# First attention of a four-part transformer kernel: PSUM banks of score and max products, and the beat of the second skew product

## Chip, cores and metric

The kernel runs on all 8 cores of one Trainium2 chip (two dies of four). Each core runs the same program on its own half of a sequence, and no core waits for another. The metric is the device time of the slowest core, in microseconds (us).

## What is computed

Four blocks, one after the other, on x of 4 sequences x 512 tokens x 288 channels, each sequence with a condition vector of 288. Cut to what matters:

```python
def L0(x, c):                                    # first block
    sh1, sc1, g1, sh2, sc2, g2 = split(silu(c) @ w_adaln + b_adaln, 6)
    q, k, v = heads(modulate(ln(x), sh1, sc1) @ w_qkv + b_qkv)      # 16 heads of 18
    attn = softmax(q @ k.T * 18 ** -0.5)
    x = x + g1 * ((attn @ v) @ w_proj + b_proj)
    xn = modulate(ln(x), sh2, sc2)
    cw = top-2-of-4 gates, softmaxed(xn @ w_gate)
    return x + g2 * sum_e cw[e] * (gelu(xn @ w1[e] + b1[e]) @ w2[e] + b2[e])

def L1(x, c):                                    # a rotation in a subspace of 64
    U, _ = qr(P)                                 # P is 288 x 64
    v = silu(c) @ W.T + b                        # 2016 numbers
    A = skew-symmetric 64 x 64 matrix with v above the diagonal, -v below
    z = x @ U
    return x + (z @ expm(A) - z) @ U.T

# L2, L3: attention blocks like L0, with one dense MLP each (L2 normalises q and k)
```

## The kernel before

A core holds all 512 tokens of its sequence as four tiles of 128 rows, since keys and values are needed for all of them. Every engine has its own instruction list, written out by hand in the same loops (`attention`, `hidden`, `side` and so on exist once for each engine), and the lists meet through semaphores. So the order on each engine is fixed in the code: an instruction whose semaphore isn't there yet holds up all that stands behind it on that engine.

The first attention (`attention(0)`) runs in 64 *beats*. It goes over four groups of four heads, 16 beats to a group, and over blocks of 128 keys, four beats to a block. In each beat:

- TensorE (PE) makes one *score product* (`scores`, L535), a block of 128 keys against 512 queries of one head, into a PSUM bank. ScalarE takes its exponential out of the bank into `pT` (`exponent`, L1243).
- PE makes up to two *max products* (`max_scores`, L504), q times k for a later group, of which VectorE takes the maximum of each row (`maximum`, L1406). 64 of them are made in all, 15 ahead of the beats and the last in beat 39. The maxima go into the score products as further rows of the operands, by way of a transpose (`max_rows`, L520) and a small transfer.
- From beat 46 on (`DENSE_FROM`) PE makes two *filler products* per beat whose result nobody uses (`product_for_nobody`, L511 and L512), in banks 4 and 5.
- In every fourth beat PE makes the eight *value products* of the block before (`values`, L555), and in some beats those for the softmax denominators (`denominators` L564, `inverses_spread` L572).
- At the end stands *side work* of the second block, placed by `side_work()`. Most of it is a chain of 64 column steps that orthogonalises P: three products on PE (`column_products`, L617), five small instructions on VectorE (`step`, L1586 to L1596), and again. Two *skew products* (`skew_product`, L649) make v of the rotation, one half each.

A skew product has three chunks of 96 channels, four products each, all in PSUM bank 6. (A product of plain fp32 shows as two records in the trace, so a chunk has eight; score and max products are of another kind and show as one.) It reads weights (`w_skew`) that lie in three staging buffers, one to a chunk. All weights go through these same three buffers in a fixed order (`PIECES`), and SyncE (SP), whose queue issues the loads, waits for the user of a buffer before it fills it again:

```python
if i >= STAGES:
    old = PIECES[i - STAGES]
    if old[0] == "skew":
        sp.wait_ge(*on("skew_kept", old[1]))
```

So the three chunks of the second skew product are loaded when VectorE has copied the result of the first out of PSUM (`skew_kept`). After the copy of the second, SP loads three weight pieces of the second expert, moves the rows of the triangle in eight small transfers (L1004), and then waits for the attention's projection. ScalarE waits for the moves before it makes the outputs of the next layer norm (`modulated`, L1176), since these reuse `h_full`.

PSUM has eight banks. `open_bank` gives a product a bank and makes PE wait until the bank's last content has been read. In the first attention scores have banks 0, 1, 2 in turn, max products 4 and 5, value sums bank 3, side work and small transposes bank 6, column steps bank 7. In the later attentions, which have no column steps, max products have 4, 5 and 7. Bank 6 is used by denominators in beat 54 and by `inverses_spread` in beat 59.

Of the kernel before, what the change touches and what calls it, by code (L numbers as in the profile page):

```python
# [61 lines left out]
CENTER_AT = (5, 7, 8)  # L62
R_BEAT = 10
LATE_BEAT = 1
DENSE_FROM = 46
MODS_FROM = (None, 49, None, None, 44, None)

# [15 lines left out]
def side_work():  # L83

    slots = {}

    def put(slot, *item):
        slots.setdefault(slot, []).append(item)

    places = [("pre", 0)] * 4 + [("start", i) for i in range(4)] + [("bounce", 0)] * 6 + [("max", 2 * i + 1) for i in range(7)]  # L90
    left = D - len(places)
    places += [("beat", 0, 62 * i // left) for i in range(left)]
    for j, place in enumerate(places):
        put(place, "step", j)
    for i, place in enumerate((15, 15, 62 * (48 - D + left) // left + 1)):
        put(("beat", 0, place), "root", i)
    put(("tail", 0), "root", 3)
    put(("tail", 1), "lengths", 0)

    hidden_places = []  # L100
    for e in range(E):
        hidden_places += [("fc1", e, m) for m in range(MH)]
        hidden_places += [("fc2", e, t, k) for t in range(TB) for k in range(3)] if e < E - 1 else [("fc2", e, 0, 0)]
    chain = [("pivot", j) for j in range(D)] + [("turn", k) for k in range(TURNS)]
    for i, item in enumerate(chain):
        put(hidden_places[(i + 1) * len(hidden_places) // len(chain) - 1], *item)
    for h in range(2):
        put(("beat", 0, 47 + 3 * h), "skew", h)
    series = [("fold", i) for i in range(3)] + [("norm", i) for i in range(NORM_PARTS)]
    series += [("series", i) for i in range(TAYLOR)] + [("square", i) for i in range(SQUARINGS)]  # L110
    beside = []
    for e in range(E):
        beside += [("fc1", e, m) for m in range(1, MH, 2)]
        beside += [("fc2", e, t, k) for t in range(TB) for k in (1, 2)]
    beside = beside[:beside.index(("fc2", E - 1, 0, 1))]
    for i, item in enumerate(series):
        put(beside[i * len(beside) // len(series)], *item)

    for part in range(MOD_PARTS):
        put(("fc1", 1, 2 + part), "mods", (2, part))  # L120
        for p in (1, 4):
            slots.setdefault(("beat", p // 4, MODS_FROM[p] + 2 * part), []).insert(0, ("mods", (p, part)))
        for p, slot in ((3, ("bounce", 1)), (5, ("bounce", 2))):
            put(slot, "mods", (p, part))
    return slots


SIDE = side_work()


# [9 lines left out]
def block_at(g, step, u):  # L140

    if g:
        return step, u
    return 2 * (step % 2) + u // 2, 2 * (step // 2) + u % 2
# [29 lines left out]
class Book:  # L178
# [15 lines left out]
    def on(self, name, key=None):  # L194

        if self.known is None:
            return self.sem(name), 1
        return self.sem(name), self.known.at[name, key]
# [5 lines left out]
def build(nc, dram, known=None):  # L204
    ctx = ExitStack()
    with ctx:
# [122 lines left out]
        SUMS, SIDE_BANK, HH_BANK = 3, 6, 7  # L329
# [7 lines left out]
        def open_bank(pe, key, b):  # L337
            i = opened[b]
            opened[b] += 1
            book.banks[key] = (b, i)  # L340
            if i:
                pe.wait_ge(book.sem(f"bank_read_{b}"), i)
            return ps[:, b, :]

        def bank_filled(key):
            return book.sem(f"bank_filled_{book.banks[key][0]}"), 1
# [55 lines left out]
        def _(pe):  # L402
# [91 lines left out]
            def max_scores(l, k):  # L494

                qt = NQ[l] // P
                g, (j, t) = k // (G * qt), divmod(k % (G * qt), qt)
                bank = open_bank(pe, (l, "M", k), (4, 5, HH_BANK)[k % 3] if l else 4 + k % 2)
                if k % (G * qt) == 0:
                    for other in (f"q{g}", f"k{g}", f"k{g ^ 1}"):  # L500
                        pe.wait_ge(*on(f"heads_loaded_{other}", l))
                    if g == 0:
                        pe.wait_ge(*on("ones_loaded", l))
                mmul(bank, qT[:, g, j, t * P:(t + 1) * P], kT[:, g // 2, j, :],  # L504
                     start=True, stop=True).then_inc(*bank_filled((l, "M", k)))

            def product_for_nobody(beat):

                bank = open_bank(pe, ("nobody", beat), 4 + beat % 2)
                half = N // 2  # L510
                mmul(bank[:, 0:half], kT[:, 1, 0, 0:P], kT[:, 1, 1, 0:half], start=True, stop=True).then_inc(*bank_filled(("nobody", beat)))  # L511
                mmul(bank[:, half:N], kT[:, 1, 0, 0:P], kT[:, 1, 1, half:N], start=True, stop=True).then_inc(*read("nobody", beat))  # L512

            def max_rows(l, g, pair=None):

                bank = open_bank(pe, (l, "R", g, pair), SIDE_BANK)
                pe.wait_ge(*on("max_split", (l, g, pair)))
                rows = slice(0, 2 * G) if pair is None else slice(G * pair, G * (pair + 1))
                for t in range(NQ[l] // P):
                    done = nc.tensor.transpose(bank[0:rows.stop - rows.start, t * P:(t + 1) * P], mp[g % 2][:, t, rows].bitcast(F32), eye)  # L520
                done.then_inc(*bank_filled((l, "R", g, pair)))

            def scores(l, beat):

                n, per = NQ[l], N // NQ[l]
                g, r16 = divmod(beat, 16 // per)
                step, j = divmod(r16, G // per)
                bank = open_bank(pe, (l, "S", beat), beat % 3)
                if r16 == 0:
                    pe.wait_ge(*on(f"max_loaded_{g % 2}", (l, g)))  # L530
                if g == 0 and r16 == 8 // per:
                    pe.wait_ge(*on("late_max_loaded", l))
                for i in range(per):
                    kb, h = block_at(g, step, j * per + i)
                    done = mmul(bank[:, i * n:(i + 1) * n], kT[:, g // 2, h, kb * P:(kb + 1) * P],  # L535
                                qT[:, g, h, 0:n], start=True, stop=True)
                done.then_inc(*bank_filled((l, "S", beat)))
# [156 lines left out]
            def attention(l):  # L694
# [8 lines left out]
                for k in range(tiles_until(l, -1)):  # L703
                    max_scores(l, k)
                    if k in values_at(l):
                        t = values_at(l).index(k)
                        project_rows(l, "V", t)
                    if k == NQ[l] // P * G // 2:
                        max_rows(l, 0, 0)
                    if l == 0:  # L710
                        side("max", k)
                for beat in range(nb):
                    scores(l, beat)
                    for k in range(tiles_until(l, beat - 1), tiles_until(l, beat)):
                        max_scores(l, k)
                    if l == 0 and beat >= DENSE_FROM:
                        product_for_nobody(beat)
# [20 lines left out]
            def inside(l, beat, per):  # L738
                g, r = divmod(beat, per)
                if beat == LATE_BEAT:  # L740
                    max_rows(l, 0, 1)
# [412 lines left out]
        def _(act):  # L1154
# [50 lines left out]
            def max_rows(l, g, pair=None):  # L1205
                bank = filled(act, l, "R", g, pair)
                n, r = NQ[l], D * (g % 2) + KM
                late = pair == 1
                heads = slice(0, G) if pair is None else slice(2 * pair, 2 * pair + 2)
                rows = mT[(g + late) % 2][0:2 * (heads.stop - heads.start), 0:n]  # L1210
                if g == 1:
                    act.wait_ge(*on("late_max_loaded", l))
                if g >= 2:
                    act.wait_ge(*on(f"max_loaded_{g % 2}", (l, g - 2)))
                run(rows, bank[0:2 * (heads.stop - heads.start), 0:n], ACT.Copy).then_inc(*read(l, "R", g, pair))  # L1215
                wait_read(act, l, "R", g, pair)
                loaded = dma("late_max_loaded", l) if late else dma(f"max_loaded_{g % 2}", (l, g))
                nc.scalar.dma_start(qT[r:r + 2, g, heads, 0:n].bitcast(F32), rows).then_inc(*loaded)
# [7 lines left out]
            def keep_sums(l, g):  # L1226
                bank = filled(act, l, "A", g)
                run(oT[g][:, 0:NQ[l]], bank[:, 0:NQ[l]], ACT.Copy).then_inc(*read(l, "A", g))
                wait_read(act, l, "A", g)
                act.sem_inc(*sig("sums_kept", (l, g)))  # L1230
# [14 lines left out]
            def attention(l):  # L1245
# [12 lines left out]
                for beat in range(nb):  # L1258
                    exponent(l, beat)
                    g, r = divmod(beat, per)  # L1260
                    if g and r == per * 3 // 16:
                        keep_sums(l, g - 1)
                    if beat == LATE_BEAT:
                        max_rows(l, 0, 1)
# [753 lines left out]
```

## Time and profile before

| | |
|---|---|
| median of 3 runs | 745.22 us (742.69 to 749.78) |
| profiled execution | 751.29 us; span of its slowest core, core 4: 749.5 us |
| spans of the 8 cores | 731.8 to 749.5 us |
| PE busy on core 4 | 597.5 us (80%) |
| VectorE, ScalarE, GpSimd busy | 421.3, 263.9, 192.7 us |
| mean granted clock of PE | 0.845 on core 4, 0.869 on core 5 (the fastest) |

The span goes from the first to the last instruction of a core; the execution takes 1.8 us more. All times in the rows are counted from the start of the span of the core that they are from. The granted clock is a share of PE's full 2.4 GHz; PE runs at one of two levels, so a mean between 0.5 and 1 says how long it was at each. PE's matmuls are pipelined and their ends modelled: records overlap, and PE may show as busy while it is not at its peak. The beats are found in the trace by their score products: the 48th L535 of a core is beat 47, the first one ahead of L649.

### The profile page before, as it was taken

The page shows a single profiled execution, that of the slowest core. Times are in us where ns is not written, and L with a number is a line of the kernel's source. Part 1 is how long each engine was busy: PE and PEld are TensorE (multiplying, and loading weights), DVE is VectorE, ACT ScalarE, POOL GpSimd, SP SyncE. Part 2 cuts the span into 40 slices and gives each one's busy share as a digit, 9 for nine tenths or more (in the row PEclk, how much of TensorE's full clock was granted, in tenths as well). Part 3 has the DMA queues.
Part 4 walks back from the last instruction along what each step waited for, and adds up shares of the span by engine and source line. Part 5 has one row for each costly group of instructions (what it writes and reads, how often), then busy time and mean ns, then how long its engine had stood idle before and what let it go on. Part 6 is the DMA issues. An engine that isn't in the chain of part 4 may idle for free.

```text
span 749.5 us, 9445 instructions; the slowest of 8 cores (731.8 to 749.5 us)
## 1 busy us (share of the span) xinstructions
PE 597.5 (80%) x3208; PEld 413.3 (55%) x3208; DVE 421.3 (56%) x1274; ACT 263.9 (35%) x429; POOL 192.7 (26%) x178
## 2 busy tenths in 40 slices
PE   2764988988997889989989888417999899646877
PEld 1453754554575567768677766215454468434447
DVE  5754876674334456676766854726873433446531
ACT  2310133343222550540624513201577271404743
POOL 4100015301003342270542624000142143201613
PEclk9985769697559797999999996657999979879989
DMA  8384311110310202041150310267112140451100
GB/s 217 112 270 128 90 33 33 30 43 2 102 50 4 78 2 72 0 139 60 64 169 1 95 57 18 84 190 178 33 41 67 20 154 27 131 167 37 41 2 17
DMA packets 30666, 57.30 MB, mean 76 GB/s; under 512 B 3126, under 2 KB 16314, under 8 KB 30618
## 3 DMA queue, kind: packets, MB, share of 16 engines
q1 hardware_dynamic: 26748, 50.04, 22.9%
q10 hardware_dynamic: 3870, 6.65, 2.6%
q8 instruction: 26, 0.43, 0.2%
q14 instruction: 22, 0.18, 0.1%
HBM read 45.50 MB, written 10.03 MB: 74 GB/s over the span
## 4 chain that ended last, share of the span: by engine, by line
PE 51%; DVE 26%; DMA 10%; issue 5%; ACT 5%; POOL 1%; SPq 1%; DVEq 1%; ACTq 0%
PE ps L555 6%; PE ps L535 5%; PE ps L439 4%; PE ps L617 4%; DVE mx L1406 4%; DMA qT<-q_parts 4%; PE ps L504 3%; PE ps L440 3%; PE ps L441 3%; PE ps L786 3%; DVE v_c L1596 3%; PE ps L788 2%; PE ps L787 2%; DMA qT<-xhat 2%; DMA q_parts<-pT 2%
## 5 line engine op out<-in xcount | busy, mean ns | idle before, releaser
L1406 DVE TENSOR_REDUCE mx<-ps 128x1 f32<-128x512 f32 x160 | 103.4, 685 | 58.6 <-PE ps L504 52.6
L1243 ACT ACTIVATE pT<-ps 128x512 f32<-128x512 f32 x160 | 90.1, 597 | 128.2 <-PE ps L535 120.8
L1063 POOL TENSOR_TENSOR w_l<-stage,w_h 128x1152 fp32r<-128x1152 f32 (+1 forms) x21 | 49.9, 2380 | 238.9 <-ACT w_h L1185 238.9
L504 PE MATMUL ps<-kT,qT 128*128 128x512 f32 x160 | 72.0, 485 | 40.1 <-DMA qT<-q_parts 37.5
L1069 POOL TENSOR_TENSOR hid_l<-hid,hid_h 128x512 fp32r<-128x512 f32 (+1 forms) x54 | 65.8, 1220 | 130.6 <-ACT hid_h L1282 130.1
L535 PE MATMUL ps<-qT,kT 128*128 128x512 f32 (+1 forms) x192 | 78.4, 450 | 10.5 <-DMA qT<-xhat 9.6
L617 PE MATMUL ps<-v_c 96*96 96x64 f32 (+54 forms) x384 | 56.8, 290 | 35.8 <-DVEq L1599 30.5
L617 PEld LDWEIGHTS ps<-v_c 96*96 96x96 f32 x384 | 52.1, 214 | 58.0 <-DVEq L1599 46.2
L786 PE MATMUL ps<-w_h,hid_h 128*128 128x288 f32 x198 | 65.5, 331 | 0.8 <-DVE w_l L1376 0.8
L504 PEld LDWEIGHTS ps<-kT,qT 128*128 128x128 f32 x160 | 35.5, 228 | 51.2 <-issue 38.5
L555 PE MATMUL ps<-pT,vals 128*32 128x512 f32 (+1 forms) x384 | 61.9, 620 | 1.9 <-ACT pT L1243 1.5
L1280 ACT ACTIVATE hid<-ps,b 128x512 f32<-128x512 f32 (+1 forms) x54 | 35.1, 650 | 80.2 <-PE ps L443 80.0
L787 PE MATMUL ps<-w_l,hid_h 128*128 128x288 f32 x198 | 60.6, 306 | 0.0
L788 PE MATMUL ps<-w_h,hid_l 128*128 128x288 f32 x198 | 60.4, 305 | 0.0
L535 PEld LDWEIGHTS ps<-qT,kT 128*128 128x128 f32 x192 | 38.7, 215 | 32.1 <-issue 25.1
L439 PE MATMUL ps<-h_high,w_h 128*128 128x512 f32 (+1 forms) x108 | 47.2, 437 | 4.1 <-ACT h_high L1177 4.1
L440 PE MATMUL ps<-h_low,w_h 128*128 128x512 f32 (+1 forms) x108 | 43.3, 401 | 0.0
L441 PE MATMUL ps<-h_high,w_l 128*128 128x512 f32 (+1 forms) x108 | 43.2, 400 | 0.0
L786 PEld LDWEIGHTS ps<-w_h,hid_h 128*128 128x128 f32 x198 | 39.2, 198 | 6.1 <-issue 4.4
L787 PEld LDWEIGHTS ps<-w_l,hid_h 128*128 128x128 f32 x198 | 39.5, 199 | 0.1
L1215 ACT ACTIVATE xhat<-ps 8x512 f32<-8x512 f32 (+3 forms) x15 | 7.7, 513 | 90.1 <-PE ps L520 90.1
L788 PEld LDWEIGHTS ps<-w_h,hid_l 128*128 128x128 f32 x198 | 39.3, 199 | 0.0
(230 smaller groups left out, 1057.6 us busy)
## 6 DMA issues: line engine op xcount, KB each, us to landing
stage<-in_L_w SPq DMA_DIRECT2D x24, 576.0 KB, 4.0
mod_columns<-in_mod_columns SPq DMA_DIRECT2D x6, 864.0 KB, 7.9
kT<-k_parts SPq DMA_DIRECT2D x12, 432.0 KB
qT<-q_parts SPq DMA_DIRECT2D x8, 432.0 KB
k_parts<-pT ACTq DMA_DIRECT2D x6, 512.0 KB, 4.1
stage<-in_L_w_qkv SPq DMA_DIRECT2D x6, 432.0 KB, 3.5
stage<-in_L_w SPq DMA_DIRECT2D x6, 432.0 KB, 4.1
stage<-in_w_skew SPq DMA_DIRECT2D x6, 384.0 KB, 5.1
```

What stands on the lines that cost most here:

```text
L439: mmul(out, w[0][c], h[0][c], start=(c == 0), stop=False)
L440: mmul(out, w[0][c], h[1][c], start=False, stop=False)
L504: mmul(bank, qT[:, g, j, t * P:(t + 1) * P], kT[:, g // 2, j, :], start=True, stop=True).then_inc(*bank_filled((l, "M", k)))
L535: done = mmul(bank[:, i * n:(i + 1) * n], kT[:, g // 2, h, kb * P:(kb + 1) * P], qT[:, g, h, 0:n], start=True, stop=True)
L555: done = mmul(av_bank[0][HP * j:HP * (j + 1), 0:n], vals[:, kb, HP * h:HP * (h + 1)], pT[:, step % 2, u * n:(u + 1) * n], start=(kb == 0), ...
L617: done = mmul(bank[0:CH, j:D], v_c[:, c, j:j + 1].to_broadcast([CH, CH]), v_c[:, c, j:D], start=(c == 0), stop=(c == NC3 - 1))
L786: mmul(bank[:, 0:C], hi, w2_h[:, m, :], start=(m == 0), stop=False)
L787: mmul(bank[:, 0:C], hi, w2_l[:, m, :], start=False, stop=False)
L788: done = mmul(bank[:, 0:C], lo, w2_h[:, m, :], start=False, stop=(m == MH - 1))
L1069: gp.tensor_tensor(hid_l[:, m, 0:n], hid[m % 3][:, 0:n], hid_h[:, m, 0:n].bitcast(F32), ALU.subtract).then_inc(*sig("hidden_low", (l, e, m)))
L1243: run(pT[:, step % 2, j * N:(j + 1) * N], bank, ACT.Exp, scale=SCALE).then_inc(*read(l, "S", beat))
L1406: v.tensor_reduce(mx[g % 2][:, t * G + j:t * G + j + 1], bank, AX_X, ALU.max).then_inc(*read(l, "M", k))
```

## The change

In the first attention alone, score products get banks 0 and 1 instead of 0, 1, 2, and max products 4, 5 and 2 instead of 4 and 5. The second skew product moves from beat 50 to beat 57, with VectorE's copy of its result; the first stays in beat 47. The number of instructions on every engine is the same. The sequence of SP's queue is the same too.

```diff
+SKEW_AT = (47, 57)
...
     for h in range(2):
-        put(("beat", 0, 47 + 3 * h), "skew", h)
+        put(("beat", 0, SKEW_AT[h]), "skew", h)
...
-                bank = open_bank(pe, (l, "M", k), (4, 5, HH_BANK)[k % 3] if l else 4 + k % 2)
+                bank = open_bank(pe, (l, "M", k), (4, 5, HH_BANK if l else 2)[k % 3])
...
-                bank = open_bank(pe, (l, "S", beat), beat % 3)
+                bank = open_bank(pe, (l, "S", beat), beat % (3 if l else 2))
```

## Rows read from the trace of the kernel before

**Rows 1.** Span and mean granted clock of four of the eight cores.
```profile
core 0: 745.6 us, clock 0.851
...
core 2: 742.1 us, clock 0.848
...
core 4: 749.5 us, clock 0.845
...
core 6: 738.0 us, clock 0.847
```

**Rows 2.** Chain that ended last, core 4, 190 to 250: start, duration, what.
```profile
193.35 8.02 DMA stage<-in_w_skew
...
247.25 0.78 ACT h_full L1176
```

**Rows 3.** PE on core 4, beats 50 and 51; brackets: idle before, its releaser.
```profile
194.62 0.77 PE L535 MATMUL ps<-qT,kT 128*128 128x512 f32 x1
...
197.62 0.78 PE L617 MATMUL ps<-v_c 96*96 96x8 f32 x6
199.33 0.64 PE L649 MATMUL ps<-stage,silu 96*32 96x256 f32 x8 [0.94 <-DMA stage<-in_w_skew]
...
201.41 1.08 PE L649 MATMUL ps<-stage,silu 96*32 96x256 f32 x8 [0.31 <-DMA stage<-in_w_skew]
202.42 0.80 PE L535 MATMUL ps<-qT,kT 128*128 128x512 f32 x1
```

**Rows 4.** SP's queue on core 4: issues, and the time they take together.
```profile
192.53 1.25 SPq L902 DMA_DIRECT2D stage<-in_w_skew  x3
...
204.41 5.47 SPq L1004 DMA_DIRECT2D folded<-h_full  x8
241.04 0.56 SPq L1008 DMA_DIRECT2D small<-in_c_small  x1
```

**Rows 5.** Windows, cores 4 (four), 5, 6 (two), 2 (two), 0: stretch, length, busy, clock.
```profile
88.20:126.90 38.70, 34.16 (x147) 19.70 (x146) 28.35 (x91) 13.34 (x21) 9.51 (x4) 0.74 0.11 32
126.90:186.90 60.00, 52.68 (x281) 29.96 (x281) 36.51 (x138) 22.66 (x39) 14.23 (x8) 0.78 0.08 23
...
186.90:202.42 15.52, 13.78 (x88) 7.61 (x88) 4.18 (x23) 2.39 (x4) 0.00 (x0) 0.61 0.32 77
202.42:227.92 25.50, 24.96 (x125) 18.39 (x121) 9.26 (x46) 7.65 (x13) 0.61 (x1) 0.62 0.19 65
...
121.30:178.20 56.90, 48.22 (x281) 27.21 (x281) 36.52 (x138) 22.67 (x39) 14.24 (x8) 0.86 0.08 25
...
184.50:197.60 13.10, 13.10 (x89) 7.78 (x88) 4.18 (x23) 2.39 (x4) 0.00 (x0) 0.57 0.33 91
197.60:215.30 17.70, 16.61 (x124) 12.07 (x120) 9.25 (x46) 7.43 (x13) 0.61 (x1) 1.00 0.29 94
...
181.20:192.30 11.10, 8.38 (x89) 4.81 (x88) 4.18 (x23) 2.28 (x4) 0.00 (x0) 1.00 0.40 108
192.30:216.80 24.50, 23.95 (x125) 17.45 (x121) 9.27 (x46) 7.65 (x13) 0.62 (x1) 0.65 0.25 68
...
197.40:223.50 26.10, 25.57 (x125) 18.96 (x121) 9.27 (x46) 7.65 (x13) 0.62 (x1) 0.61 0.20 63
```
The columns after the length are busy us (and instructions) of PE, PEld (weight loads), DVE (VectorE), ACT (ScalarE) and POOL (GpSimd), then PE's granted clock, the DMA share and GB/s. Every stretch goes from the start of one beat's score product to that of another. For cores 4, 6 and 2 the last two are beats 47 to 51 and 51 to 63; the row of core 0 is beats 51 to 63. The first two of core 4 are beats 0 to 16 and 16 to 47; the row of core 5 is beats 16 to 47.

**Rows 6.** Waits of weight loads, core 4, 88 to 182: total us, times, longest.
```profile
PEld ps L504 <- DVE mx L1406: 3.1, 5, 1.4
```

**Rows 7.** Weight loads on core 4, beats 4 and 10; brackets as in rows 3.
```profile
98.16 0.29 PEld L504 LDWEIGHTS ps<-kT,qT 128*128 128x128 f32 x1 [0.83 <-DVE mx L1406]
...
112.14 0.19 PEld L504 LDWEIGHTS ps<-kT,qT 128*128 128x128 f32 x1 [1.36 <-DVE mx L1406]
112.74 0.29 PEld L504 LDWEIGHTS ps<-kT,qT 128*128 128x128 f32 x1 [0.41 <-DVE mx L1406]
```

**Rows 8.** ScalarE on core 1: exponential of beat 51.
```profile
195.62 0.60 ACT L1243 ACTIVATE pT<-ps 128x512 f32<-128x512 f32 x1 [4.27 <-PE ps L535]
```

**Rows 9.** PE on core 1: score product of beat 53.
```profile
196.66 0.40 PE L535 MATMUL ps<-qT,kT 128*128 128x512 f32 x1
```

## Prediction

> **What bounds the kernel now.** I read the spans of all cores first. The slowest is core 4 (749.5 us); core 6, with the same program, needs 738.0 [rows 1]. So the question is what core 4 pays and core 6 doesn't. Second, the chain of work that ended last, in the beats of the first attention: its longest piece there is a transfer of `w_skew`, 8.02 us that end at 201.37 [rows 2]. Third, TensorE's order of work on core 4 around it. The eight products of a chunk of the second skew product (L649) each come after idle time put down to that transfer, 0.94 us at 199.33, 0.31 us at 201.41 [rows 3]. The product stands at the end of beat 50 (score product at 194.62), and beat 51 begins only at 202.42. The transfer couldn't have come sooner: SP issues it at 192.53, when the first skew product of beat 47 has been copied out, as both share three staging buffers [rows 4].
>
> Fourth, the windows, with the granted clock. The reader is to see here that the wait is the smaller loss. Beats 51 to 63, from start to start, take 25.50 us on core 4 at a clock of 0.62 and 17.70 us on core 6 at 1.00, with the same 124 or 125 products [rows 5]. A share between 0.50 and 1.00 is a mix of the two levels, 1.2 and 2.4 GHz. Core 6 came to beat 51 without idle time: PE is busy in all 13.10 us of beats 47 to 50. Core 4 was idle for 1.7 of its 15.52 us. Core 2 is the clearest: at 1.00 through beats 47 to 50, it is idle for 2.7 of 11.10 us there, and then falls to 0.65 for beats 51 to 63, though PE is busy in 23.95 of those 24.50 us. Core 0 is like core 4, cores 3 and 7 like core 2, cores 1 and 5 like core 6: five of eight cores pay, three don't. The order in the rows is: idle time for the transfer, then low clock for most of the attention's rest.
>
> Fifth, what the banks cost: the waits of the weight loads of max products (L504) for VectorE's maximum: 3.1 us in 5 times between 88 and 182 us on core 4 [rows 6]. No wait of a score product for its bank is found in the first attention.
>
> **The change part by part.** *The second skew product moves from beat 50 to 57.* Sum for core 4, beats 47 to 63, now 15.52 + 25.50 = 41.0 us. Afterwards: beat 47's score product to the end of beat 50's column product is unchanged, 186.90 to 198.40, 11.5 us [rows 3, 5]. Beats 51 to 63 at the high level take core 6's 17.7 us [rows 5]. The product itself goes into them: three chunks of at most 0.64 us, 1.9 us. Together 31.1 us, a gain of 9.9 us. Core 2: its busy time 8.4 us in beats 47 to 50, both products within, and 17.7 us make 26.1 instead of 35.6, a gain of 9.5 us. Core 6: it only moves a product, 0.
>
> Is the load hidden at beat 57? Seven beats at 17.7/12 = 1.48 us are 10.3 us, so on core 4 the product would stand at about 198.4 + 10.3 = 208.7 us, 7 us after its last chunk landed. On the fastest pattern, core 2's, beats 47 to 50 and 10.3 us put it some 17 us after 181.2, at 198, where the chunks were in before 192.3 [rows 5]. If that cover is gone, the price is today's.
>
> What moves along: on VectorE the copy of the result stands behind beat 57's column step instead of beat 50's. Queued behind it are a partial modulation sum and beat 59's step; PE has beat 58's scores, filler products and value products to do in the meantime, so I take 0; the other end is one wait of 0.5 us. Bank 6 has no other user between the denominators of beat 54 and the inverses of beat 59. On SP the three weight loads and the eight row moves of the triangle follow the copy. Now the moves begin at 204.41 and take 5.47 us [rows 4]; afterwards they end at about 208.7 + 1.9 + 8 = 219. The next thing in SP's queue waits for the projection, 241.04 now, about 231 then. ScalarE waits for the moves before the second normalisation's outputs, 247.25 now, about 237 [rows 2]. At least 12 us of cover on both: 0.
>
> *Max products on three banks.* Two waits are seen on core 4: 0.83 us at beat 4 (98.16), and at beat 10 1.36 us (112.14) and 0.41 us right behind it [rows 7]. With three banks the first goes. At beat 10 the first product is free at once, and the second still waits for the maximum that ends the wait at 112.14 now: it starts 0.6 us sooner. Not all reaches the end, as VectorE's maxima are in a row there: I count 0.7 for the first and 0.6 for the second, 1.3 us. Ends: 0, if VectorE sets the pace, and 3.1, all such waits [rows 6].
>
> *Scores on two banks.* Score product b must now wait for the exponential of b-2 instead of b-3. The tightest place that I found in eight cores is beat 53 on core 1, at the high level: the exponential of beat 51 there runs from 195.62 for 0.60 us [rows 8], to 196.22, and the product starts at 196.66 [rows 9]. It is 0.44 us late already, so the new wait is met. I take 0; the end is one exponential, 0.60 us, at the ten or so places that come near, 6 us.
>
> *Sum.* Core 4: 749.5 - 9.9 - 1.3 = 738.3. Core 0: 745.6 - 11.2 = 734.4; core 2: 742.1 - 10.8 = 731.3; core 6: 738.0 - 1.3 = 736.7 [rows 1]. The slowest is then at 738.3, and with the 1.8 us that the profiled execution takes beside its span (751.29 against 749.5) 740.1: 11.2 us less. That execution is 6.1 us above the median of the runs, 745.22, and part of the excess may be this very loss. If the slowest core of a median run may only come down to where core 6 is (738.0 + 1.8 = 739.8, less 1.3), it gains 6.7 us: 738.5. By the full 11.2 it is 734.0. I take the middle, **736 us**.
>
> **The rivals.** *Clock stays low all the same.* Core 4 is at a low clock in beats 47 to 50 too. If it doesn't rise, or on core 2 falls anyway, only idle time is saved: 11.5 + 25.5 + 3 x 1.08 (the last chunk as in rows 3, colder than the 0.64) = 40.2, a gain of 0.8 and 1.3 for the banks: 743. For it: after the fall PE was busy throughout and the clock didn't come back for most of the stage. Against it: core 6 had the same products without the wait and was at 1.00 for all of beats 51 to 63.
>
> *The banks give more.* A denser stretch around beats 4 and 10 could also bring the clock up sooner. Core 5 does beats 16 to 47 in 56.90 us at 0.86, core 4 in 60.00 at 0.78 [rows 5]: 3 us for the slowest core, and as much again for beats 0 to 16: 730.
>
> *It doesn't do what it says.* The load is late at 57 as well, because queues other than those seen hold it: 744, the banks alone.
>
> *Slower: two score banks let the clock go.* Place: beats 0 to 47, where today's PE is at a mixed clock. Each score product that waits for an exponential puts idle time between two groups, as the transfer did at beat 50, and the clock falls. Price: from 0.86 to 0.78 costs 3.1 us in beats 16 to 47, so 0.78 to 0.50 costs 11 us, and beats 0 to 16 in proportion of their length (38.7 us at 0.74 already, against 60.0) some 6 us. With nothing gained behind beat 47 it makes 745 + 17 - 1 = 761. It decides when exponentials come more than 0.44 us later, relative to the products, than on core 1. For it: ScalarE also does weight copies there. Against it: it had that work when these slacks were taken.
>
> The Trainium skill ("TensorE: Matmul & The Clock Gate", section "A second HAM failure mode: psum-queue depth-cycling") describes a kernel whose matmuls go round PSUM banks and idle briefly and often between groups, so that the clock swings between its levels and throughput is lost. By that rule the change would end at this last rival's 761 rather than at 736; what the trace has of it is the fall after beat 50 [rows 3, 5], which came from a transfer and not from a bank.
>
> **How the numbers follow.** A difference under about 1% (7.5 us) can't be told from none here: the three runs alone are 7 us apart. Chances: forecast 0.60 (own range 731 to 742, the ends of the bank costs and of the median's place), banks give more 0.11, clock stays low 0.16, doesn't do what it says 0.05, slower 0.08. The range reaches from 730 to 745, which leaves out the slower rival and some of the tails. Faster by over 1% (under 737.8): the forecast's lower two thirds and the second rival, 0.40 + 0.11, with a little of the rest: 0.53. Slower by over 1% (over 752.7): 0.08. Within 1%: 0.39.
>
> **What would show it.** Right: no idle time before L649 that is put down to `w_skew`; beats 51 to 63 at about 19.6 us and a clock near 1.00 on all cores; no wait of L504 for a maximum at beats 4 and 10, and none of L535 for an exponential; SP's row moves over before the projection. Wrong: L649 without a wait, and yet a clock near 0.6 behind it; L535 with idle time ended by ScalarE; a slowest core that lost its time elsewhere, in stages that the change doesn't touch, since eight cores each draw their clock there and the maximum counts.

## The result, and the profile after

The changed kernel takes 740.74 us (median of 13 runs, 736.53 to 743.47) beside 748.14 us for the kernel before on the same chips (13 runs, 742.69 to 753.93). The ratio is 0.9897, with a 95% interval of 0.9869 to 0.9925: about 1% faster. The forecast was 736 against 745.22, a ratio of 0.988. (Ratios here compare undisturbed executions only, so a ratio can differ a little from that of two medians.) The profiled execution takes 740.86 us, its slowest core 739.0.

Spans of the same four cores as in [rows 1]; the slowest core is now core 2, and core 4 is second:

```profile
core 0: 727.8 us, clock 0.871
...
core 2: 739.0 us, clock 0.864
...
core 4: 736.7 us, clock 0.859
...
core 6: 727.0 us, clock 0.872
```

The chain that ended last, core 2, from 180 to 250 (answers to [rows 2]; all lines of the kernel are one further down now, so L650 is the skew product and L1177 the layer norm's output):

```profile
185.20 2.71 PE ps L650 x24
204.58 1.43 PE ps L650 x24
...
233.71 0.78 ACT h_full L1177
```

The transfer of `w_skew` is gone from the chain; both skew products stand in it with their own time alone.

TensorE on core 2 around beats 51 and 57 (answers to [rows 3]):

```profile
193.58 0.99 PE L618 MATMUL ps<-v_c 96*96 96x8 f32 x6
194.43 0.48 PE L536 MATMUL ps<-qT,kT 128*128 128x512 f32 x1
...
195.60 0.67 PE L618 MATMUL ps<-v_c 96*96 96x7 f32 x6 [0.46 <-DVEq L1600]
...
203.91 0.67 PE L618 MATMUL ps<-v_c 96*96 96x3 f32 x6 [0.51 <-DVEq L1600]
204.51 1.50 PE L650 MATMUL ps<-stage,silu 96*32 96x256 f32 x24
205.94 0.50 PE L536 MATMUL ps<-qT,kT 128*128 128x512 f32 x1
```

The reader is to see two things. All 24 records of the second skew product follow without idle time, in 1.50 us. And beat 51's column product waits 0.46 us for VectorE: the column step of beat 50 used to run while TensorE did the skew product, and that cover has moved away.

SP's queue on core 2 (answers to [rows 4]):

```profile
188.49 1.25 SPq L903 DMA_DIRECT2D stage<-in_w_skew  x3
...
207.93 5.44 SPq L1005 DMA_DIRECT2D folded<-h_full  x8
227.50 0.56 SPq L1009 DMA_DIRECT2D small<-in_c_small  x1
```

The load is issued 16 us before its user. The row moves end at 213.4, 14 us before SP's next transfer and 20 us before ScalarE needs them.

Windows of core 2 (beats 0 to 16, 16 to 47, 47 to 51, 51 to 63), core 6 and core 0 (47 to 51, 51 to 63 each), columns as in [rows 5]:

```profile
88.20:126.00 37.80, 32.33 (x146) 18.10 (x145) 28.50 (x91) 13.44 (x21) 9.48 (x4) 0.77 0.11 33
126.00:182.90 56.90, 48.23 (x283) 27.04 (x281) 36.52 (x138) 22.68 (x39) 14.27 (x8) 0.86 0.08 25
182.90:194.40 11.50, 11.50 (x63) 7.16 (x63) 3.36 (x18) 2.39 (x4) 0.00 (x0) 0.51 0.38 104
194.40:214.40 20.00, 18.45 (x147) 12.89 (x146) 10.07 (x51) 7.44 (x13) 0.62 (x1) 1.00 0.26 83
...
177.00:183.90 6.90, 6.41 (x65) 4.29 (x64) 3.36 (x18) 2.28 (x4) 0.00 (x0) 1.00 0.24 63
183.90:206.60 22.70, 21.28 (x147) 14.13 (x145) 10.07 (x51) 7.43 (x13) 0.61 (x1) 0.85 0.34 106
...
180.10:187.00 6.90, 6.42 (x65) 4.29 (x64) 3.36 (x18) 2.28 (x4) 0.00 (x0) 1.00 0.27 74
187.00:207.00 20.00, 18.43 (x147) 12.89 (x146) 10.07 (x51) 7.43 (x13) 0.61 (x1) 1.00 0.37 117
```

Beats 51 to 63 took up to 26.1 us before, with one skew product fewer in them; now they take 20.0 us at a clock of 1.00 on five cores, core 2 and core 0 among them, and 22.7 us at 0.85 on three (cores 1, 5, 6).

Waits of max products on core 2, 88 to 183 (answers to [rows 6]), and its weight loads in beat 10 (answers to [rows 7]):

```profile
PEld ps L505 <- DVE mx L1407: 0.8, 2, 0.4
```

```profile
111.38 0.29 PEld L505 LDWEIGHTS ps<-kT,qT 128*128 128x128 f32 x1 [0.37 <-DVE mx L1407]
```

On the other cores these waits are 0.8 to 1.6 us, where they were 1.9 to 4.2; the wait in beat 10 is 1.13 us on six of the eight cores, so core 2's 0.37 is the short end. No score product waits for an exponential on any core.

The first attention of each core, from the starts of its score products, as a mean over eight cores of one profiled execution per kernel (us; the experiments below are in the same table):

| kernel | beats 0-16 | 16-32 | 32-47 | 47-51 | 51-63 | 47-63, longest core |
|---|---|---|---|---|---|---|
| before | 38.2 | 31.2 | 27.6 | 12.8 | 22.1 | 41.0 |
| after | 37.0 | 29.7 | 27.8 | 9.2 | 21.0 | 31.5 |
| move alone | 37.8 | 31.1 | 28.1 | 10.3 | 20.3 | 31.5 |
| banks alone | 37.3 | 30.1 | 28.1 | 12.1 | 21.3 | 36.9 |
| one score bank | 38.4 | 31.3 | 34.5 | 9.5 | 25.4 | 40.8 |
| no fillers | 37.0 | 29.6 | 27.9 | 9.7 | 27.5 | 39.6 |
| fillers from 40 | 36.3 | 29.3 | 28.7 | 6.9 | 21.9 | 32.4 |
| more fillers | 37.2 | 29.5 | 28.1 | 8.6 | 21.1 | 32.6 |
| both fillers | 37.3 | 29.4 | 28.5 | 6.9 | 21.1 | 28.0 |
| both, product at 50 | 36.6 | 29.9 | 29.0 | 11.4 | 24.3 | 41.9 |

From beat 63 to the end the mean core takes 521 to 523 us in these kernels, single cores 517 to 528. (The stages of "first product earlier" are told at that run.)

### The profile page after: what moved, and what is told of

It is laid out like the page before. It is cut to its first block, busy times and chain, and to the rows that moved or that the text cites. A ratio compares the mean times of both kernels' runs of the same rounds, so it can differ in the third digit from the quotient of the medians.

```text
span 739.0 us, 9445 instructions; the slowest of 8 cores (727.0 to 739.0 us)
## 1 busy us (share of the span) xinstructions
PE 583.4 (79%) x3208; PEld 401.9 (54%) x3208; DVE 417.2 (56%) x1274; ACT 264.2 (36%) x429; POOL 193.0 (26%) x178
## 4 chain that ended last, share of the span: by engine, by line
PE 49%; DVE 28%; DMA 10%; issue 6%; ACT 5%; POOL 1%; SPq 1%; DVEq 1%; ACTq 0%
PE ps L556 7%; PE ps L536 5%; DVE mx L1407 4%; PE ps L440 4%; PE ps L618 4%; DMA qT<-q_parts 4%; PE ps L505 4%; PE ps L441 3%; PE ps L442 3%; DVE v_c L1597 3%; PE ps L787 2%; DMA qT<-xhat 2%; DMA q_parts<-pT 2%; DVE w_l L1377 2%; PE ps L789 2%
## 5 line engine op out<-in xcount | busy, mean ns | idle before, releaser
L505 PE MATMUL ps<-kT,qT 128*128 128x512 f32 x160 | 70.9, 478 | 37.6 <-DMA qT<-q_parts 36.6
L618 PE MATMUL ps<-v_c 96*96 96x64 f32 (+54 forms) x384 | 52.9, 278 | 41.5 <-DVEq L1600 33.0
L536 PE MATMUL ps<-qT,kT 128*128 128x512 f32 (+1 forms) x192 | 75.1, 434 | 9.9 <-DMA qT<-xhat 9.0
L618 PEld LDWEIGHTS ps<-v_c 96*96 96x96 f32 x384 | 47.4, 198 | 64.2 <-DVEq L1600 49.7
L536 PEld LDWEIGHTS ps<-qT,kT 128*128 128x128 f32 x192 | 37.4, 209 | 32.0 <-issue 24.8
L1186 ACT ACTIVATE w_h<-stage 128x1152 fp32r<-128x1152 f32 (+2 forms) x36 | 36.9, 1034 | 5.6 <-DMA stage<-in_L_w 4.9
```

The source lines that it names most:

```text
L618: done = mmul(bank[0:CH, j:D], v_c[:, c, j:j + 1].to_broadcast([CH, CH]), v_c[:, c, j:D], start=(c == 0), stop=(c == NC3 - 1))
```

## The experiments

**The move alone.** The changed kernel with the banks of before; `SKEW_AT = (47, 57)` stays.

```diff
-                bank = open_bank(pe, (l, "M", k), (4, 5, HH_BANK if l else 2)[k % 3])
+                bank = open_bank(pe, (l, "M", k), (4, 5, HH_BANK)[k % 3] if l else 4 + k % 2)
...
-                bank = open_bank(pe, (l, "S", beat), beat % (3 if l else 2))
+                bank = open_bank(pe, (l, "S", beat), beat % 3)
```

> Only the second skew product moves to beat 57; the banks stay as they were before. Theory A (the gain is the idle time for the transfer and the low clock behind it, the banks add about 1 us): 6 to 7 us less than before, ratio near 0.991; beats 50 to 63 take about 22 to 25 us on all cores, beats 0 to 16 about 38.2 us on the mean of the cores as before, with both waits of L504 at beats 4 and 10 still there. Theory B (the banks give half of it, by a denser start that keeps the clock up in beats 16 to 32): only 4 to 5 us less, ratio near 0.994, and beats 16 to 32 at 31 us on the mean as before instead of 29.7.

Ratio to before 0.9935 (0.9904 to 0.9965), 4.9 us of 749. That is theory B's number, though the interval takes in theory A's 0.991 too, and the stages say the same: beats 47 to 63 are at 30.6 us on the mean, as in the changed kernel, while beats 16 to 32 stay at 31.1, as theory B had it.

**The banks alone.** The changed kernel with the second skew product back in beat 50.

```diff
-SKEW_AT = (47, 57)
+SKEW_AT = (47, 50)
```

> Only the banks change; the second skew product stays in beat 50. Theory A: 1 us less than before, ratio 0.998 to 1.000; five or so of the eight cores still wait for the transfer and take 30 to 33 us for beats 50 to 63. Theory B: 3 us less, ratio near 0.996, with beats 0 to 32 at 66.7 us on the mean of the cores instead of 69.4. Rival C (two score banks cost): slower than before, with idle time of L535 ended by ScalarE.

Ratio 0.997 (0.9937 to 1.0003), 2.2 us, just not clear of none, and between the two theories. Together with the move alone it makes 0.9935 x 0.997 = 0.9905, the changed kernel's 0.990. Beats 0 to 32 are at 67.4 us on the mean, against 69.4 before: 0.8 from beats 0 to 16 and 1.1 from 16 to 32. Four cores still wait for the transfer and fall behind it. Rival C falls: L536 has no wait for ScalarE. (The two bank changes were run together only.)

**The first product earlier instead.** The second stays in beat 50, with the old banks, and its load is issued sooner.

```diff
-SKEW_AT = (47, 57)
+SKEW_AT = (41, 50)
```

(and the two bank lines as in the first experiment)

> Banks as before, the second skew product stays in beat 50, the first moves from beat 47 to 41, so that the load of the second is issued six beats sooner. Theory A: no idle time for the transfer at beat 50, so the clock holds behind it: as good as the move to 57 alone, 6 to 7 us less than before, beats 51 to 63 at about 18 us and a clock near 1.00. Rival D (it is the place of the product and not its wait: a product of 24 small pieces behind value products in beat 50 lets the clock fall): the wait is gone and yet the clock is near 0.65 in beats 51 to 63, within 2 us of before.

Ratio 0.9942 (0.9901 to 0.9984), 4.3 us where theory A had 6 to 7, within 0.1% of the move alone. Core 4 here, beats 47 to 51 with the second skew product in them, and 51 to 63:

```profile
183.80:191.00 7.20, 6.71 (x66) 4.38 (x65) 3.76 (x22) 2.28 (x4) 0.00 (x0) 1.00 0.00 0
191.00:210.30 19.30, 18.20 (x124) 12.78 (x120) 9.27 (x46) 7.44 (x13) 0.62 (x1) 0.91 0.25 86
```

No transfer runs in beats 47 to 51 (DMA share 0.00), and the clock stays at 1.00 there and at 0.91 behind. Seven of eight cores look like this. So the place of the product isn't what costs; rival D falls. What this version gains behind beat 47 it gives back in part in beats 32 to 47 (28.8 us on cores 4 to 7, against 27.6 on the mean before), where the first product now stands. The eighth core, core 2, is the slowest of this execution (746.9 us). Beats 47 to 51 and 51 to 63 there:

```profile
191.63:203.31 11.68, 11.68 (x64) 7.36 (x64) 3.75 (x22) 2.39 (x4) 0.00 (x0) 0.50 0.00 0
203.31:228.75 25.44, 24.90 (x125) 18.34 (x121) 9.27 (x46) 7.66 (x13) 0.62 (x1) 0.62 0.19 65
```

Its clock fell in beat 46 and came back only in beat 59, with no wait for a transfer and TensorE busy nearly throughout. So a late transfer is one way to the low clock, and not the only one; what brought it down on this core is not shown.

**Scores in one bank.**

```diff
-                bank = open_bank(pe, (l, "S", beat), beat % (3 if l else 2))
+                bank = open_bank(pe, (l, "S", beat), beat % (3 if l else 1))
```

> The changed kernel with scores in bank 0 alone, so that each score product waits for the exponential of the beat before. The forecast's terms: with two banks that wait is met 0.3 us or more before the product; with one it stands on the path wherever two score products follow closely, some 20 beats of 64 without a column step between, 0.6 to 1 us each: 12 to 20 us more than the changed kernel if idle time alone counts, and more if the clock falls with it. If the rival is right that small waits at the score bank pull the clock down, the mean clock of beats 0 to 47 goes from about 0.8 towards 0.5, and the time is 25 us or more above the changed kernel.

763.75 us (median of 10), 1.0152 of before (1.0102 to 1.0202), 2.6% above the changed kernel by the two ratios, 19 us. Weight loads of score products on core 4 from 84 to 200, and its windows for beats 0 to 47 and 47 to 63:

```profile
PEld ps L536 <- ACT pT L1244: 9.9, 12, 1.2
```

```profile
87.00:195.10 108.10, 96.16 (x426) 54.91 (x425) 65.78 (x228) 36.85 (x59) 23.78 (x11) 0.69 0.08 24
195.10:235.90 40.80, 39.48 (x208) 26.57 (x208) 13.44 (x69) 10.04 (x17) 0.62 (x1) 0.60 0.22 70
```

So the wait exists, and one bank fewer than the change leaves makes it 10 us in 12 places up to beat 47 (13.3 us in 17 places over all beats). The 19 us lie where idle time alone was expected, but they aren't idle time: TensorE's matmuls are idle for 11.9 of the 108.1 us of beats 0 to 47 here, where the cores of the changed kernel have 12.1 to 14.2. What grew is the busy time, with the clock: on the mean of the cores it is 0.75 in beats 0 to 47 against 0.81 in the changed kernel, most of it lost in beats 32 to 47 (0.60 against 0.78). That is part of the way to the slower rival's 0.5. So the slower rival's mechanism is borne out, but it starts one bank below the change.

**No filler products.**

```diff
-DENSE_FROM = 46
+DENSE_FROM = 64
```

> The changed kernel without any filler products: 36 products fewer, 0.24 to 0.42 us of TensorE time in each of 18 beats. If only TensorE's work counted this would be up to 4 us faster. Theory A (what the move gained is mostly clock, and the clock there hangs on a dense TensorE): beats 47 to 63 at a clock near 0.5 to 0.6 on all cores and 3 us or more slower than the changed kernel on the slowest core, although no product waits for a transfer.

747.48 us (median of 10), ratio 0.9963 (0.9930 to 0.9997): less work, and yet 0.7% above the changed kernel by the ratios. Core 7, beats 47 to 51 and 51 to 63:

```profile
177.90:187.30 9.40, 8.69 (x57) 4.70 (x56) 3.36 (x18) 2.28 (x4) 0.00 (x0) 0.63 0.42 112
187.30:214.80 27.50, 25.84 (x121) 14.34 (x121) 10.07 (x51) 7.44 (x13) 0.61 (x1) 0.57 0.21 65
```

No product waits for a transfer, but the clock is low behind beat 51, and beats 51 to 63 take 25.0 to 29.1 us on the eight cores against 19.9 to 22.7 with fillers. This is the forecast's first rival, "the clock stays low all the same", made to happen.

**Fillers from beat 40, more fillers, and both.** In the changed kernel, the first with `DENSE_FROM = 40`, the second with

```diff
+                for again in range(2 if 51 <= beat < 61 else 0):
+                    mmul(bank[:, 0:half], kT[:, 1, 0, 0:P], kT[:, 1, 1, 0:half], start=True, stop=True)
```

behind the first filler product, the third with both.

> The changed kernel, and filler products from beat 40 on instead of 46: twelve more small products that nobody uses, some 0.25 us each at the high level, 3 us of TensorE time in all. Theory A says that three to five cores come to beat 47 at the low level and lose 3 to 5 us in beats 44 to 51; if the fillers lift the clock there, beats 40 to 51 take 18 us instead of 21 to 23 on these cores, and the slowest core gains 1 to 3 us against the changed kernel. If they don't, they cost 1 to 3 us.

> The changed kernel with two more filler products, of 256 columns, in each of beats 51 to 60, which stand before the column products that wait about 0.5 us for VectorE there. If it is this idle time that lets the clock fall behind beat 51 on some cores (theory A): beats 51 to 63 at 20 to 21 us on all eight cores instead of 20.0 to 22.7, the slowest core 0 to 2 us better. If the fall has another cause, the fillers cost their own time, 10 beats x 0.24 us less what the waits cover, 1 to 2 us, and some cores still fall.

> As the run with more filler, and filler products from beat 40. Theory A: beats 47 to 51 at 6.9 us on all cores (as fillers from 40 made them) and beats 51 to 63 at 20 to 21 us: beats 47 to 63 at 27 to 28 us on every core instead of 27 to 31.5, less 1 to 2 us spent on fillers in beats 40 to 47; the time is 2 to 4 us below the changed kernel. Otherwise within 2 us of it.

Fillers from 40 alone: 0.9916 (0.9874 to 0.9958), no better than the changed kernel. All eight cores came to beat 47 at the high level, but five fell later. Core 0, beats 47 to 51 and 51 to 63:

```profile
181.40:188.30 6.90, 6.42 (x64) 4.29 (x64) 3.36 (x18) 2.28 (x4) 0.00 (x0) 1.00 0.30 74
188.30:213.80 25.50, 24.42 (x147) 16.89 (x146) 10.07 (x51) 7.54 (x13) 0.61 (x1) 0.73 0.30 92
```

More fillers alone: 0.988 (0.9838 to 0.9922), equal to the changed kernel; 21.1 us for beats 51 to 63 on each of the eight cores, as theory A had it, but three of them still came to beat 47 at the low level.

Both: 0.9804 (0.9742 to 0.9866), from four executions. This was repeated:

> The kernel with filler products from beat 40 and two more in each of beats 51 to 60, once more, beside the changed kernel on the same chip. Theory A (clock): 28 us for beats 47 to 63 on every core, ratio to before 0.980 to 0.984, some 4 to 5 us below the changed kernel. If the first result was luck of few runs: within 2 us of the changed kernel.

> The changed kernel once more, for that comparison: ratio to before 0.987 to 0.993; beats 47 to 63 between 27 and 31.5 us depending on the core's clock.

0.9861 (0.9816 to 0.9906) for both fillers, 0.9909 (0.9867 to 0.9950) for the changed kernel beside it. Core 4 with both, beats 47 to 51 and 51 to 63:

```profile
179.00:185.90 6.90, 6.42 (x65) 4.28 (x64) 3.36 (x18) 2.28 (x4) 0.00 (x0) 1.00 0.25 71
185.90:207.10 21.20, 20.40 (x168) 15.25 (x167) 10.06 (x51) 7.66 (x13) 0.61 (x1) 1.00 0.34 111
```

In both executions all eight cores need 28.0 us for beats 47 to 63. It is the fastest version found, 0.5% to 0.9% below the changed kernel in the two comparisons; their intervals overlap with the changed kernel's in the second, so its lead over that is likely and not settled, while it beats the kernel before clearly.

**Both fillers, the second product back in beat 50.**

```diff
-SKEW_AT = (47, 57)
+SKEW_AT = (47, 50)
```

(against the version with both fillers)

> The best kernel with the second skew product back in beat 50. All cores then come to beat 50 at the high level, so all of them should meet the transfer late. Theory A: idle time for the transfer of 3 to 5 us on every core, the clock falls behind it on most cores in spite of all fillers, beats 47 to 63 at 35 us or more instead of 28, the time 6 to 9 us above the best kernel. If the idle time alone counts and the fillers hold the clock: 3 to 5 us above it, at a clock near 1.00.

747.53 us, ratio 0.9998 (0.9968 to 1.0028): all that the best version had gained is gone, 1.4% or some 10 us beside its repeat. TensorE on core 0, beat 50 (here L652 is the skew product and L538 the score product), then the windows of beats 47 to 51 and 51 to 63:

```profile
192.26 0.67 PE L620 MATMUL ps<-v_c 96*96 96x8 f32 x6
194.04 0.64 PE L652 MATMUL ps<-stage,silu 96*32 96x256 f32 x8 [1.10 <-DMA stage<-in_w_skew]
195.37 0.64 PE L652 MATMUL ps<-stage,silu 96*32 96x256 f32 x8 [0.69 <-DMA stage<-in_w_skew]
196.49 0.64 PE L652 MATMUL ps<-stage,silu 96*32 96x256 f32 x8 [0.48 <-DMA stage<-in_w_skew]
```

```profile
185.90:197.10 11.20, 8.44 (x89) 4.87 (x88) 4.19 (x23) 2.28 (x4) 0.00 (x0) 1.00 0.40 107
197.10:226.50 29.40, 29.14 (x144) 22.89 (x140) 9.26 (x46) 7.65 (x13) 0.62 (x1) 0.60 0.19 56
```

All eight cores now come to beat 50 at the high level and wait for the transfer there. Seven of them lose the clock behind it, for a short or a long part of the stretch (beats 51 to 63 in 21.5 to 29.5 us), and one, core 6, holds 1.00 and takes 19.2. The skew product of 1.5 us counts in the first stretch here and in the second in the best version. So on core 0 the wait by itself costs 11.2 - 6.9 - 1.5 = 2.8 us, and the clock 29.4 - (21.1 - 1.5) = 9.8. Core 0 is near the worst; by the means of the table it is 11.4 - 6.9 - 1.5 = 3.0 us in the first stretch and 24.3 - 19.6 = 4.7 behind it.

## Why the prediction was right, and where it missed

**The wait, and the clock behind it: right, and shown.** The forecast read from three cores that idle time for the transfer comes first and the low clock second. Taking the wait away without moving the product (first product earlier) lifts the clock behind it; putting the wait back into the best version lowers it on seven of eight cores; leaving the fillers out lets it fall without any wait. So on the cores that met the transfer late, the wait was the trigger and the clock, on the mean, the larger part of the price. It isn't the only trigger: besides the run without fillers, core 2 of "first product earlier" was at the low level from beat 46 to beat 59 with no such wait.

**The load is hidden at beat 57: right.** It was issued 16 us ahead on the slowest core, and L650 has no idle time. SP's moves have 14 us of cover, where 12 were counted.

**Scores on two banks, 0 us: right,** and the margin is one bank: with one the wait is 9.9 us on core 4 up to beat 47. The tightest place before isn't beat 53 on core 1 (0.44 us), as the forecast has it, but beat 50 on cores 3 and 7, where the product starts 0.36 us behind the exponential; that is enough as well. Of the Trainium skill's rule on matmuls that cycle through PSUM banks ("TensorE: Matmul & The Clock Gate", section "A second HAM failure mode: psum-queue depth-cycling") the one-bank run shows the direction, a lower clock with frequent short waits (0.75 on the mean core in beats 0 to 47, against 0.81); with the two banks of the change no such wait is there, so the rule has nothing to act on.

**Third bank for max products, 1.3 us: the wait was as worked out, the total was low.** The first wait at beats 4 and 10 went, and the second product of beat 10 still waits, 1.13 us on six cores. The forecast's sum had said so; its list of signs (no wait at beats 4 and 10) had not. Beats 0 to 16 gained 1.2 us on the mean, with the banks alone 0.8. But another 1.1 to 1.5 us came in beats 16 to 32, where max products hardly waited: 6 of 8 cores took 31.9 us there before, 1 of 8 after. That is the rival "the banks give more" in part; its clock draw came in beats 16 to 32 (beats 32 to 47 stayed at 27.6 to 27.8 us), its 730 us did not. Beats 16 to 32 on core 4 before and on core 1 after:

```profile
126.90:158.80 31.90, 28.48 (x149) 16.54 (x148) 21.48 (x76) 13.06 (x22) 10.77 (x6) 0.79 0.13 40
```

```profile
123.60:153.10 29.50, 25.19 (x149) 14.44 (x148) 21.44 (x76) 13.03 (x22) 10.76 (x6) 0.88 0.14 43
```

The same products take 3.3 us less busy time, at a clock of 0.88 instead of 0.79, and the idle time is no smaller. Over all profiled executions the stretch takes 31.8 to 31.9 us wherever the clock falls in beat 22, and 28.7 to 29.7 us where it falls in beat 24 or 26 (the one-score-bank run left out). It falls in beat 22 on 20 of 24 cores with two banks for max products, and on 9 of 72 with three. So what the banks gave there is clock.

**The step that missed: "beats 51 to 63 at about 19.6 us and a clock near 1.00 on all cores".** Five cores took 20.0: beat 51 grew from 1.02 us (core 6 before) to 1.71, since its column product lost its cover (0.46 us of idle time on core 2), a term that the forecast had not counted, and the skew product was cheaper (1.50 us for 1.9). Three cores (1, 5, 6) took 22.7 us at 0.85. Those three had been at the high level since before beat 47, and the clock fell at beat 57, behind a stretch in which TensorE waits up to 0.5 us for VectorE ahead of column products; the skew product itself then ran at the low level, 2.79 us on core 1. With fillers at that place all eight stayed at 1.00 until beat 63. The waits alone don't decide it: core 0 also came to beat 47 at the high level, though only since beat 46 (the three since beat 43), had the same waits, and held it; why is open. So beats 47 to 63 are worth 4.8 us on the mean core (34.9 to 30.1) and 9.5 from the longest to the longest, where the forecast had 9.9 for core 4.

**The sum.** The move alone measured 4.9 us of the slowest core where the forecast's 736 holds 7.9 for it (9.2 less 1.3), and the banks 2.2 where it holds 1.3. From the slowest core of the profiled execution before (core 4) to the slowest after (core 2), beats 0 to 47 gave 4.0 us where the forecast has 1.3, beats 47 to 63 gave 9.5 where it has 9.9, and the stages behind beat 63 took 3.1 back (521.6 to 524.7 us) where it has 0: 10.5 us of span in all, for 11.2. That this comes so near is in part luck, as two terms missed in opposite directions.

The median gained less, 7.4 us, as the profiled execution before was 3.2 us above the median of its 13 runs (751.29 against 748.14). The forecast had seen three runs, and took the middle between 6.7, by a slowest core that takes over from elsewhere, and 11.2 in full; the measured 7.4 lies near the lower end. Such a core took over: after the change, core 2 is 12.0 us behind core 6, the fastest, and 9.0 of these lie ahead of beat 0 and behind beat 63, in stages that the change doesn't touch.

What stays open: why the clock falls in beat 24 or 26 instead of beat 22. The denser beats 4 and 10 ahead of it are the likely cause, but no run separates them from anything else that the third max bank does.

## What to carry to other kernels

When a transfer's wait stands in a dense stretch of TensorE, read the granted clock of the stretch behind it and compare cores: the wait may be the smaller part of its price. Look for the load's trigger and put work between it and the user, or fire the trigger sooner; where other engines leave short gaps at every step, a few products put into the gaps can hold the clock. They aren't free: beats 51 to 63 take 21.1 us with the two more per beat, and 20.0 on the cores that held the clock without them. And where the time is a maximum over cores, count what the next-slowest core leaves of a gain before naming it.

## What the runs showed that was not expected

Less work made the kernel slower: without filler products it lost 0.7% against the changed kernel, and with 32 more of them (12 from beat 40, 20 in beats 51 to 60) it measured 0.5% and 0.9% below it, a gain that is likely and not settled. And neither half of the additional fillers gained anything clear of noise alone (0.9916 and 0.988 against 0.9897); only with both was every core at 1.00 from beat 47 to 63.
